# Clears of expert rows shared out anew among three queues, and attention's scatters issued in fours

**Profile.** The page is one execution under the profiler, slowest core; times in us unless marked ns, Lnnn a source line. Parts: engine busy times, 40 slices in busy tenths (PEclk is TensorE's granted clock), DMA queues, the critical chain, the costliest instruction groups (busy, mean ns, idle before and its releaser), DMA issues. The chain is left out here.

```text
span 969.5 us, 23162 instructions
## 1 busy us (share of the span) xinstructions
PE 834.7 (86%) x6360; PEld 644.8 (67%) x6360; DVE 653.1 (67%) x3241; ACT 487.7 (50%) x1602; POOL 541.5 (56%) x531
## 2 busy tenths in 40 slices
PE   5798888868899999978998997788699999999850
PEld 3566666654588789556776775556577888888730
DVE  3678888654255555366899999786356666666597
ACT  3677777753033343336766665312345555555520
POOL 1006666777367777596055557673655666656630
PEclk9899999889999999998999999789899999999965
DMA  9964421107799997652012242896588555554596
GB/s 319 344 212 172 175 76 60 48 16 269 237 276 319 316 302 118 119 195 88 2 73 91 85 150 108 336 371 214 184 258 288 171 160 154 163 161 138 155 413 236
DMA packets 112991, 183.47 MB, mean 189 GB/s; under 512 B 18631, under 2 KB 86809, under 8 KB 111842
## 3 DMA queue, kind: packets, MB, share of 16 engines
q1 hardware_dynamic: 76194, 122.02, 38.1%
q0 software_dynamic: 29088, 50.52, 18.1%
q10 hardware_dynamic: 7584, 9.45, 3.0%
HBM read 106.38 MB, written 90.86 MB: 203 GB/s over the span
## 5 line engine op out<-in xcount | busy, mean ns | idle before, releaser
L1009 POOL DMA_INDIRECT buf<-R,RI x240 | 235.8, 983 | 218.0 <-ACT R L1177 105.9
L799 PE MATMUL PS<-R,XT 128*128 x632 | 152.6, 365 | 10.9 <-DVE XT L1645 10.9
L325 PE MATMUL PS<-R 128*128 128x256 f32 (+2 forms) x352 | 110.0, 443 | 12.2 <-DMA R<-in_ctxT 10.2
L1645 DVE COPY XT<-PS 128x256 f32<-128x256 f32 x222 | 94.0, 423 | 38.8 <-PE PS L330 36.4
L799 PEld LDWEIGHTS PS<-R,XT 128*128 128x128 f32 x632 | 104.6, 194 | 19.1 <-issue 12.4
L1352 ACT ACTIVATE SL<-PS 128x128 f32<-128x128 f32 (+1 forms) x158 | 42.2, 267 | 110.7 <-PE PS L799 107.8
L1177 ACT ACTIVATE R<-R,MX 128x120 f32<-128x120 f32 x256 | 80.1, 387 | 32.7 <-DVE MX L1467 32.7
L325 PEld LDWEIGHTS PS<-R 128*128 128x128 f32 (+1 forms) x352 | 64.1, 200 | 41.8 <-issue 33.3
L1177 ACT ACTIVATE R<-PS,MX 128x120 f32<-128x120 f32 x256 | 71.5, 367 | 38.9 <-DVE MX L1467 38.9
L1935 DVE TENSOR_TENSOR AC<-SL,PS 128x128 f32<-128x128 f32 (+1 forms) x158 | 43.3, 274 | 61.8 <-ACT SL L1352 60.4
L1044 POOL DMA_INDIRECT yb<-YT,DI x65 | 63.3, 973 | 34.3 <-DVE DI L1635 28.5
(11 more groups left out here) (218 smaller groups left out, 1928.7 us busy)
## 6 DMA issues: line engine op xcount, KB each, us to landing
R<-in_ew SPq DMA_DIRECT2D x64, 384.0 KB, 5.7
BX<-buf SPq DMA_DIRECT2D x128, 140.0 KB
R<-buf SPq DMA_DIRECT2D x94, 140.0 KB
R<-in_w SPq DMA_DIRECT2D x8, 1536.0 KB, 15.1
R<-yb SPq DMA_DIRECT2D x8, 1536.0 KB, 20.9
buf<-Z SPq DMA_DIRECT2D x8, 1120.0 KB, 13.6
yb<-Z SPq DMA_DIRECT2D x17, 512.0 KB, 3.3
R<-yb SPq DMA_DIRECT2D x16, 512.0 KB, 3.5
```

The source lines that it names most:

```text
L325: m = e.matmul(out_, left, right, start=(i == 0), stop=(i == len(pairs) - 1))
L799: x = e.matmul(PS[:, 2 + j % 2, 0:2 * wd], XT[:, j % 3, k, :], src[:, bass.ds(regs[j], 1), k * 2 * wd:(k + 1) * 2 * wd].rearrange("p a n - ...
L1009: e.indirect_dma_start(out=(buf1 if l else buf0)[:, :], out_offset=bass.IndirectOffsetOnAxis(ap=RI[:, n % 6, k:k + 1].bitcast(U32), axis=0 ...
L1645: e.tensor_copy(XT[:, j % 3, :, :], two(PS[:, j % 2, 0:256])).then_inc(S["d_xt"], 1)
```

**Timings so far.**

- time, median of 3 runs: 967.52 us (965.65 to 969.67)
- profiled execution, its own time: 971.25 us
- span in its trace: 969.5 us
- mean granted TensorE clock: 0.951 of full
- PE busy: 834.7 us (86%)
- VectorE busy: 653.1 us (67%)
- GpSimd busy: 541.5 us (56%)
- ScalarE busy: 487.7 us (50%)
- GpSimd scatters (L1009): 240, 983 ns mean, 235.8 us
- GpSimd idle ahead of scatters: 218.0 us

**Computes.**

```python
x = x + L0_xattn(layernorm(x), ctx)     # 16 heads, 8 x 256 queries, 120 keys, key mask
x = x + L0_ffn(layernorm(x))            # top 8 of 64 experts, capacity 128, shared expert
x = x + L1_xattn(layernorm(x), ctx)     # 16 heads, biases
x = x + L1_ffn(layernorm(x))            # below
...
# L1_ffn: top 6 of 32 experts within 2 of 4 groups, anchors: one of 16 by the first choice
g = einsum('th,ehi->tei', x, w_gate); u = einsum('th,ehi->tei', x, w_up)
eo = einsum('tei,eih->teh', silu(g) * u, w_down)
routed = einsum('te,teh->th', cw, eo)
shared = silu(x @ shared_w_gate) * (x @ shared_w_up) @ shared_w_down
out = routed + shared + 0.1 * anchor
```

**Change tried.** Clears: SyncE issues 0 to 7 (before 0 to 3), ScalarE 8 to 19 among the shared expert's steps (before 4 to 15) and 20 to 27 in one run after that and ahead of its first expert tile, GpSimd 28 to 31 (before 16 to 31). Loads of tiles wait for the clears of the experts that they can hold. Scatters: GpSimd's program no longer follows the pipeline's slots with waits on VectorE's and ScalarE's signals ahead of each scatter; row tile after row tile, the first four and the others each wait for a number of units whose values TensorE has finished (`s_o`).

```diff
-            for x in range(4):
+            for x in range(8):
                 pad(x)                                   # SyncE
...
                 if i == 0:
-                    w.wait_ge("pad_s", 16 * 4)
-                elif i == 4:
+                    w.wait_ge("pad_s", 16 * 8)
+                elif i == 8:
                     w.wait_ge("pad_t", 16 * 4)
-                elif i == 8:
+                elif i == 12:
                     w.wait_ge("pad_a", 16 * 8)
-                elif i == 16:
-                    w.wait_ge("pad_b", 16 * 16)
+                elif i == 20:
+                    w.wait_ge("pad_b", 16 * 8)
+                elif i == 28:
+                    w.wait_ge("pad_c", 16 * 4)
...
+            def values_before(l, n, k):
+                late = ((9, 26, 26), (10, 27, 28), (11, 28, 29), (12, 30, 31)) if l == 0 else \
+                    ((10, 28, 29), (11, 30, 31), (12, 31, 32))
+                for tile, one, two_ in late:
+                    if n == tile:
+                        return two_ if k > 3 else one
+                return min(NU, 2 * n + 8 + l + k // 4)
...
                 for k in range(K1 if l else K0):
-                    keep_pace(l)
+                    w.wait_ge("s_o", NU * l + values_before(l, n, k))
                     e.indirect_dma_start(
...
-                    yield from pause(1 + k % 2)
...
-            sweep(0, main, nothing, finish_of(0), None, [])
+            for n in range(NT):
+                scatter(0, n)
...
-            sweep(1, main, nothing, finish_of(1), y_add(), [])
+            y_add()
+            for n in range(NT):
+                scatter(1, n)
...
-            for x in range(16, 32):
+            for x in range(28, 32):                      # GpSimd
                 r = e.value_load(PAD[0:1, x:x + 1], min_val=0, max_val=DUM_A * P)
-                e.dma_start(buf1[bass.ds(r, P), :], Z[:, :]).then_inc(S["pad_b"], 16)
+                e.dma_start(buf1[bass.ds(r, P), :], Z[:, :]).then_inc(S["pad_c"], 16)
...
-                for x in range(4, 8):
+                for x in range(8, 12):                   # ScalarE, shared_behind
                     pad(x)
...
-                for x in range(8, 12):
+                for x in range(12, 16):
                     pad(x)
...
-                for x in range(12, 16):
+                for x in range(16, 20):
                     pad(x)
...
+            for x in range(20, 28):                      # ScalarE, behind attention(1, ...)
+                pad(x)
             w.wait_ge("s_wo", 32)
```

More of the change, by code:

```diff
@@ L136 @@
     + [f"yl{i}" for i in range(3)] + [f"w1_{i}" for i in range(8)] + ["wa"]
-    + ["pad_s", "pad_t", "pad_a", "pad_b"] + [f"ya{i}" for i in range(4)]
+    + ["pad_s", "pad_t", "pad_a", "pad_b", "pad_c", "pad_d"] + [f"ya{i}" for i in range(4)]
     + ["p_z", "p_va", "p_set", "p_y", "p_xc", "p_at"]
@@ L953, in bx1_load @@
                 if i == 0:
-                    w.wait_ge("pad_s", 16 * 4)
-                elif i == 4:
+                    w.wait_ge("pad_s", 16 * 8)
+                elif i == 8:
                     w.wait_ge("pad_t", 16 * 4)
-                elif i == 8:
+                elif i == 12:
                     w.wait_ge("pad_a", 16 * 8)
-                elif i == 16:
-                    w.wait_ge("pad_b", 16 * 16)
+                elif i == 20:
+                    w.wait_ge("pad_b", 16 * 8)
+                elif i == 28:
+                    w.wait_ge("pad_c", 16 * 4)
                 elif i == FIRST_A:
-                    w.wait_ge("pad_s", 16 * 12)
-                    w.wait_ge("pad_a", 16 * 16)
+                    w.wait_ge("pad_s", 16 * 16)
+                    w.wait_ge("pad_d", 16 * 8)
                 w.wait_ge("s_ta", E0 + max(0, i - NBX + 1))
@@ L1075, in y_add @@
                         e.tensor_tensor(X[:, n, :], X[:, n, :], yl[:, 0:256], ALU.add).then_inc(S["p_xc"], 1)
-                    yield from pause(4)
             py = Chain(S["p_y"])
-            sweep(1, main, nothing, finish_of(1), y_add(), [])
+            y_add()
+            for n in range(NT):
+                scatter(1, n)
             w.wait_ge("s_gu", 20)
@@ L1255, in pad @@
                 r = e.value_load(PAD[0:1, x:x + 1], min_val=0, max_val=DUM_A * P)
-                e.dma_start(buf1[bass.ds(r, P), :], Z[:, :]).then_inc(S["pad_t" if x < 8 else "pad_a"], 16)
+                e.dma_start(buf1[bass.ds(r, P), :], Z[:, :]).then_inc(
+                    S["pad_t" if x < 12 else "pad_b" if 20 <= x < 28 else "pad_d" if x >= R1 else "pad_a"], 16)
             def shared(l, nchunk, ready, groups):
```

**Predicted.** The prediction took the kernel, where the change acts, as bound by who hands buffers back at the seam between second attention and expert tiles. Sum: 967.5 - 3.9, about 963.5 us, range 956.5 to 968.5 us.

**After the run.** Run time stayed within half a per cent, down by 0.38%.

The changed kernel took 962.01 us (median of 8 runs, 960.20 to 969.49), the kernel before, beside it, 967.76 us (8 runs, 965.65 to 970.28): ratio 0.9962, 95% interval 0.9944 to 0.998. Measured once more it took 962.69 us against 968.75 us: ratio 0.9943 (0.992 to 0.9965). So it is faster by 0.4% to 0.6%. The profiled execution of the first measurement took 967.55 us (span 965.9 us), near the slow end of its eight; the trace of the kernel before is of a slow execution too, 971.25 us, above all of its eight. The spans of the two traces differ by 3.6 us, the medians by 5.75 us in the first measurement and 6.06 us in the second.

A forecast was written before the change was run, and what follows sets the result against it.

The forecast's parts named there:

- the stall goes: Seam, ScalarE: with four clears left on GpSimd, first put-back could start at about 669.5, ending the 8.73 us result-buffer wait.
- ScalarE's hold: Seam: eight clears just ahead of ScalarE's first tile, about 8.8 us, move its first activation from 666.75 to about 671.7.
- The last scatter of the second attention: End of the second attention: scatters keep number and order, so the last one should end where it did.
- the 3.9 us at the seam: Between second attention and expert tiles: fourteenth tile's activation at about 692.9 against 696.75, all that follows moving up 3.9 us.
- the clock dip may recur, smaller: Seam: TensorE idles about 5 us in the new gap, so the dip after the old stall may recur, smaller; unpriced.
- no net change from the scatters: Second attention: VectorE is busy 127.22 of 138.00 us; no net change expected there.
- The strongest way to a slower kernel: Second attention: back-to-back fours slow VectorE by 5%, costing 6.9 us, time about 970.5; slower by over 0.5% had 0.10.

**Why the prediction was right, and where it was not.**

**The main cause.** Between the second attention and the expert tiles (the seam) GpSimd's first put-back (the indirect DMA that takes a tile's result out of its buffer) stood behind sixteen clears, and ScalarE stood 8.73 us for a result buffer until it had landed. With four clears on GpSimd this stall is gone. Counted from the last group of the shared expert's down projections, the fourteenth expert tile's activation comes after 36.4 and 36.1 us in the two kernels with sixteen clears on GpSimd, and after 34.0, 34.0 and 34.0 us in the three traces with the change's clears: 2.4 us (in the third trace partly by chance: the first activation came 0.5 us later after that event than in the first trace, and the next thirteen took 0.6 us less). The clears alone, with the old scatters, took 965.95 us against 967.94 (ratio 0.9975, 0.9952 to 0.9999). The plainest proof is another kernel: with four of GpSimd's sixteen clears given to SyncE, no more of them on ScalarE than before, and the old scatters, it took 962.32 us against 968.75 (0.994, 0.9919 to 0.9961), as much as the whole change gains. There ScalarE waited 1.26 us for a result buffer, and the fourteenth activation came 30.8 us after the down projections, 5.6 us sooner than before, which is about what the ratio gives (0.6% of 968.75 us is 5.8). GpSimd's clears held something else too, SyncE's load of the seventeenth tile, for 6.6 us; but that load was issued at 687.10, well ahead of that tile's activation at 701.76, and TensorE waited for no load from 676 to 750 us, so it did not set the time.

**Right: the stall goes and ScalarE's hold takes a part back.** The forecast was a first put-back that no longer waits for clears, and a first activation pushed from 666.75 to about 671.7 us by eight more clears on ScalarE, with the fourteenth at about 692.9. The trace shows 671.26 and 693.40. The time forecast, 963.5 us, lies 1.5 us above the measured 962.01 and inside the range. That the sum came so near is partly luck: the seam gave less than forecast, and the rest of the gain came from where the forecast had nothing. The last scatter of the second attention stayed where it was, as forecast: it starts at 655.8 to 658.1 us in the three traces with the old scatters and at 655.8 to 658.0 in the five with the new.

**Mis-sized: the 3.9 us at the seam.** Counted from the down projections it is 36.41 - 34.04 = 2.4 us. Of the missing 1.5 us, 0.5 is that ScalarE's clears ended later against that event than reckoned (first activation 671.26 - 659.36 = 11.9 us after it, reckoned 671.7 - 660.34 = 11.4). The other 0.9 falls to the step "the clock dip may recur, smaller", to which the sum gave no price: first to fourteenth activation took 693.40 - 671.26 = 22.1 us instead of thirteen paces of 1.63 us, 21.2. The dip recurred no smaller. Over 662 to 676 us the granted clock was 0.76 of full, against 0.84 over the 21 us around the old stall. It came in two parts, at the lower level of 1.2 of 2.4 GHz: 0.50 over 666 to 668 us, after TensorE had waited 1.97 and 1.43 us for the first two loads and before ScalarE's hold stopped it, and 0.60 and 0.54 over 672 to 676 us, after it had stood 2.64 us behind the hold (the forecast had about 5 us there; TensorE still had two tiles' first matmuls to do). There the third tile's first four matmuls took 1.92 us where later groups take 1.03. Only the second part belongs to the hold: the kernels without a hold show 0.76 and 0.77 over the same 14 us.

**Where the rest came from.** The measured gain is 3.7 us by the first ratio and 5.5 us by the second, 5.75 and 6.06 us by the medians; the seam's 2.4 us leave 1.3 to 3.7. The forecast had no net change from the scatters. With the scatters alone the kernel took 966.03 us against 967.94 (ratio 0.9988, 0.997 to 1.0006), so 1 to 2 us are possible, but not shown; with twelve clears on GpSimd the new scatters made no difference (0.9946 with them, 0.994 without). What they do in all traces is spare VectorE in the second attention: the normalisation of the rows falls from 489 to 498 ns to 407 to 408 ns, about 1.4 us there, while in the first attention it does not fall. Whether this reaches the end is open. The strongest way to a slower kernel that the prediction named, fours of scatters that slow VectorE, did not come: over 488 to 626 us VectorE was busy 126.6 to 127.1 us of 138 in the five traces with the new scatters, and 127.2 to 128.4 in the three with the old ones.

**An expectation that fell.** From the first trace of the changed kernel I read a hold of 4.5 us on ScalarE and expected 957 to 959 us without it. Two kernels without the hold, one with the eight clears put back on GpSimd and one with them issued singly among the first tiles, took 961.91 and 962.16 us. That trace came from an execution of 967.55 us, 5.5 us above its kernel's median. In a second trace of the same kernel (span 961.0 us) the shared expert ended 3.6 us earlier; 2.7 us of that are two groups of its matmuls, which ran at full clock there (1.99 and 3.60 us) and mostly at the lower level in the first trace (3.78 and 4.51 us). The first activation then came at 668.12, and the kernels without the hold have it at 666.97 and 667.78. The second trace was also 1.2 us shorter behind the fourteenth activation (271.3 against 272.5 us); why is not shown. Three chains end at the seam, and the last one sets the tiles: GpSimd's clears (fourteenth activation 36.4 and 36.1 us after the down projections with sixteen), ScalarE's clears (34.0 us after them), and the first load behind the last scatter (the fourteenth activation 27.4 to 27.8 us after it in three kernels). Once the first two are out of the way the third is close behind, and taking away more of the second brings next to nothing.

**What to carry to other kernels.**

A queue of short DMA issues is serial work of the engine that issues it: look at what stands behind it in that engine's program, and move it to where the next instruction has slack, not just to another engine. When one chain is cut at a seam, measure from a common earlier event how far behind the next ones are; that gap, not the length of the removed wait, is what can be gained (here 2.4 us for a wait of 8.73). Where runs of one kernel differ by as much as the gain, take a second trace before pricing a wait from one execution.

**What the runs showed of the hardware that was not expected.**

Issuing a clear, with the reading of its place from a table, costs the issuing engine much: 1.36 us each on GpSimd ((685.75 - 664.02) / 16) and 1.09 us on ScalarE (13.05 / 12), about half of the 2.6 us from issue to landing that the profile before gives as the median of GpSimd's clears. The Trainium skill's page "DMA: Bandwidth & Descriptors", section "Issuing engines are not separate DMA queues", says that issuing on several engines saves only the time of starting the DMA, which is usually small beside the DMA itself. In this case it was not small: giving four of GpSimd's sixteen clears to SyncE took the kernel from 968.75 to 962.32 us.

The longest waits of TensorE at the seam were each followed by the lower level of its clock, whatever it waited for. After 6.96 us behind the old stall the granted clock was 0.50 over 688 to 692 us; after 5.72 us for the first load in the second trace of the changed kernel it was 0.50 over 662 to 670 us, and 0.76 and 0.77 over 662 to 676 us in the two kernels without ScalarE's hold, which waited 4.68 and 4.80 us for that load. The kernel before, where this wait was 2.09 us, kept the full clock over the same 14 us, while the first trace of the changed kernel was at 0.50 over 666 to 668 us after waits of 1.97 and 1.43 us. The lower level also comes and goes between executions of one kernel, as the shared expert's matmuls show: 3.78 us in one trace and 1.99 us in the other for the same eight.
